# Delta rule: the second batch element's triangular systems are solved inside the mixing stage

**Profiler page.** The page is one execution under the profiler, slowest core; times in us unless marked ns, Lnnn a source line. Parts: engine busy times, 40 slices in busy tenths (PEclk is TensorE's granted clock), DMA queues, the critical chain, the costliest instruction groups (busy, mean ns, idle before and its releaser), DMA issues. The chain is left out here.

```text
span 4189.8 us, 115443 instructions
## 1 busy us (share of the span) xinstructions
PE 3488.6 (83%) x41173; PEld 1836.4 (44%) x41175; DVE 2471.7 (59%) x5229; ACT 2102.0 (50%) x4024; POOL 1172.5 (28%) x2400
## 2 busy tenths in 40 slices
PE   8699999999999999760888966632779699898999
PEld 5223222232222232250655643522667566544678
DVE  7788888888888888672212257465245432235433
ACT  2488888888888888630433423311600122354332
POOL 1222222222222222026347852701633233110000
PEclk9799999999999999985999988555955699899999
DMA  1000000000000000733575533344722200233353
GB/s 54 7 6 6 6 6 6 7 6 7 6 6 7 6 6 6 263 111 121 163 233 172 164 105 137 113 148 149 253 66 74 80 10 0 101 130 130 115 184 124
DMA packets 274341, 345.03 MB, mean 82 GB/s; under 512 B 36768, under 2 KB 185248, under 8 KB 274208
## 3 DMA queue, kind: packets, MB, share of 16 engines
q1 hardware_dynamic: 237840, 288.88, 21.3%
q0 software_dynamic: 15888, 46.16, 3.6%
q10 hardware_dynamic: 20480, 8.40, 0.7%
HBM read 198.11 MB, written 135.79 MB: 80 GB/s over the span
## 5 line engine op out<-in xcount | busy, mean ns | idle before, releaser
L945 DVE TENSOR_REDUCE att_maxes<-att_ps_m 128x1 f32<-128x512 f32 x2048 | 1308.0, 685 | 231.5 <-PE att_ps_m L789 224.1
L900 ACT ACTIVATE att_prob<-att_ps_s 128x512 f32<-128x512 f32 x2048 | 1105.6, 599 | 222.8 <-PE att_ps_s L799 210.2
L799 PE MATMUL att_ps_s<-att_q_t,att_k_t 99*128 99x512 bf16 x2048 | 687.2, 386 | 8.7 <-ACT att_prob L900 7.9
L810 PE MATMUL att_ps_o<-att_prob,att_v_h 128*32 128x512 f32 x4096 | 546.3, 605 | 0.7 <-ACT att_prob L900 0.7
L787 PE MATMUL att_ps_m<-att_k_t,att_q_t 48*128 48x512 bf16 x1024 | 399.0, 390 | 16.2 <-DVE att_maxes L945 11.5
L789 PE MATMUL att_ps_m<-z_sb 48*128 48x512 bf16 x1024 | 399.5, 390 | 0.0
L787 PEld LDWEIGHTS att_ps_m<-att_k_t,att_q_t 48*128 48x128 bf16 x1024 | 94.6, 92 | 610.2 <-DVE att_maxes L945 508.1
L698 POOL CAST att_max_parts<-att_neg_max 128x4 bf16<-128x4 f32 x128 | 24.8, 194 | 1154.7 <-DVE att_neg_max L952 1154.7
L1574 DVE TENSOR_TENSOR experts_h<-experts_gs,experts_ps_g 128x128 f32<-128x128 f32 x192 | 55.2, 288 | 425.7 <-ACT experts_gs L1555 425.7
L799 PEld LDWEIGHTS att_ps_s<-att_q_t,att_k_t 99*128 99x128 bf16 x2048 | 157.7, 96 | 281.3 <-ACT att_prob L900 134.5
L1527 PE MATMUL experts_ps_g<-w_gu,experts_x_t 128*128 x768 | 220.3, 410 | 34.2 <-issue 19.8
(11 more groups left out here) (359 smaller groups left out, 6344.3 us busy)
## 6 DMA issues: line engine op xcount, KB each, us to landing
xf_t<-logits_t SPq DMA_DIRECT2D x16, 2048.0 KB, 8.4
slots_x<-zeros SPq DMA_DIRECT2D x97, 256.0 KB, 3.2
experts_xs<-slots_x SPq DMA_DIRECT2D x48, 512.0 KB
slots_y<-experts_y SPq DMA_DIRECT2D x48, 512.0 KB
logits_t<-sstat_logit SPq DMA_DIRECT2D x64, 256.0 KB
proj<-comb_pr SPq DMA_DIRECT2D x8, 1600.0 KB
mix_pr<-proj SPq DMA_DIRECT2D x32, 400.0 KB
gram_qk_in<-proj SPq DMA_DIRECT2D x32, 256.0 KB
```

What stands on the lines that cost most here:

```text
L799: pe.matmul(ps_s[bank(p, i)][:, :], k_t[0:ROWS, p, tile * P:(tile + 1) * P], q_t[0:ROWS, p, chunk * W:(chunk + 1) * W], start=True, stop=T ...
L810: mm = pe.matmul(ps_o[i * VW:(i + 1) * VW, :], v_h[:, p, group * GK + i, :], prob[:, (j * GK + i) % (RING * GK), :], start=(group == 0), s ...
L900: nc.scalar.activation(prob[:, i % (RING * GK), :], ps_s[bank(p, i)][:, :], ACT.Exp, scale=SCALE).then_inc(expd.sem, 1)
L945: v.tensor_reduce(maxes[:, p, tile, c:c + 1], ps_m[bank(p, i)][:, :], X, ALU.max).then_inc(reduced.sem, 1)
```

**Starting point.**

| what | value |
| --- | --- |
| time, median of three runs | 4191.81 us |
| time of the profiled execution | 4191.53 us |
| its span in the profile | 4189.8 us |
| PE busy | 3488.6 us (83%) |
| DVE busy | 2471.7 us (59%) |
| ACT busy | 2102.0 us (50%) |
| POOL busy | 1172.5 us (28%) |

**Reference program.**

```
def _gdn(x, Wq, Wk, Wv, Wb, Wg, Wo, bo):          # B, S, H, Dh = 2, 2048, 16, 16 here
    q = (x @ Wq).reshape(B, S, H, Dh) * Dh ** (-0.5)
    k = (x @ Wk).reshape(B, S, H, Dh); k = k / (norm(k) + 1e-06)
    v = (x @ Wv).reshape(B, S, H, Dh)
    beta = sigmoid(x @ Wb); g = sigmoid(x @ Wg)
    def step(Sst, inp):                            # for every token t, per head
        Sst = Sst * g_t
        kS = einsum('bhk,bhkv->bhv', k_t, Sst)
        Sst = Sst + b_t * einsum('bhk,bhv->bhkv', k_t, v_t - kS)
        o_t = einsum('bhk,bhkv->bhv', q_t, Sst)
```

**Patch.**

`phase_lanes` is gone. Its work is done in `phase_mix` by VectorE, in place in `gains` instead of in `t_t`: rounds 0 and 1 before the first tile, rounds 2 and 3 in pieces, one of them ahead of the first tile and one after the copies of each tile. The sizes of the pieces are budgets in microseconds, `AHEAD` and `BESIDE`, charged by a figure that stands beside each operation. SP issues the loads of `gram` and the stores of weights and inverses between the loads and stores of the tiles, and VectorE's and SP's loops over the tiles are written out. The buffers `decay` and `gains`, once they are stored, take the two halves of `w_q`.

```diff
-def phase_lanes(nc, sems, gram, decay, gains, t_p):
...
-def phase_mix(nc, sems, proj, t_p, factors, halves, w_q, gam_col, u_o, k_end, ident):
+def phase_mix(nc, sems, proj, gram, decay, gains, t_p, factors, halves, w_q, gam_col, u_o, k_end, ident):
     LOADS = 4
     HALF = H // 2
+    LAG = 5
+    ROUNDS = 2 * B
+    FACTORS = CL - 1
+    ROUND = CL + FACTORS + 2 * (CL - 2) + FACTORS
+    AHEAD, BESIDE = 10.0, 4.0
     with Phase(nc, "mix", sems) as ph:
+        g_in = ph.sb("g_in", [P, CL, 2, 2, LW // 2])
+        prod = ph.sb("prod", [P, (CL // 2) * HR * (CL // 2)])
...
+            def rows(y, r):
+                return y[r // 2 * S:(r // 2 + 1) * S]
+
+            def load_gram(r):
+                if r:
+                    sp.wait_ge(weighed, 2 * r)
+                sp.dma_start(g_in[:, :, :, :, :].rearrange("q t r a x -> q t (r a x)"),
+                             rows(gram, r).rearrange("(n t) c -> n t c", t=CL)[:, :, r % 2 * 2 * LW:(r % 2 + 1) * 2 * LW]).then_inc(gram_in, 16)
+
+            def weights_of(r):
+                return rows(t_p, r).rearrange("(n t) a r x -> n t a r x", t=CL)
+
+            def store_weighed(r):
+                sp.wait_ge(weighed, 2 * r + 2)
+                sp.dma_start(weights_of(r)[:, :, 1, r % 2, :], decay[:, r].rearrange("q j h t -> q j (h t)")).then_inc(p_stored[r // 2], 16)
+
+            def store_solved(r):
+                sp.wait_ge(solved, ROUND * (r + 1))
+                sp.dma_start(weights_of(r)[:, :, 0, r % 2, :], gains[:, r].rearrange("q j h t -> q j (h t)")).then_inc(t_stored[r // 2], 16)
+
+            load_gram(0)
...
-            staged(sp, NT, load, idle, idle, idle, idle, store, unroll=LOADS)
+            load_gram(1)
+            store_weighed(0)
+            store_solved(0)
+            load_gram(2)
+            store_weighed(1)
+            store_solved(1)
+            for t in range(NT + LAG):
+                if t % (NT // B) == 0 and t < NT:
+                    b = t // (NT // B)
+                    if b:
+                        store_weighed(3)
+                        store_solved(3)
+                    sp.wait_ge(p_stored[b], 32)
+                    sp.wait_ge(t_stored[b], 32)
+                if t < NT:
+                    load(t, t % LOADS)
+                if t == LOADS - 1:
+                    load_gram(3)
+                    store_weighed(2)
+                if t == 3 * LOADS:
+                    store_solved(2)
+                if t >= LAG:
+                    store(t - LAG, (t - LAG) % LOADS)
...
-                    nc.scalar.copy(w_q[:, half, bass.ds(t * CPT, CPT), :, :],
+                    nc.scalar.copy(w_q[half][:, bass.ds(t * CPT, CPT), :, :],
...
+            def solve(r):
+                v.wait_ge(gram_in, 16 * (r + 1))
+                for a, scale in ((0, gains), (1, decay)):
+                    two = scale[:, r].rearrange("q j (r h) t -> q j r (h t)", r=2)
+                    v.tensor_tensor(two, g_in[:, :, :, a, :], two, ALU.mult).then_inc(weighed, 1)
+                    yield 2.3
+                v.wait_ge(weighed, 2 * r + 2)
+                for j in range(CL):
+                    v.memset(gains[:, r, j, :, j], 1.0).then_inc(solved, 1)
+                    yield 0.1
+                for j in range(CL - 1):
+                    below = gains[:, r, j + 1:CL, :, j].rearrange("q t h -> q h t")
+                    v.tensor_scalar(gains[:, r, j, :, j + 1:CL], below, -1.0, None, ALU.mult).then_inc(solved, 1)
+                    yield 0.2
+                for j in range(1, CL - 1):
+                    done = ROUND * r + CL + FACTORS + 2 * (j - 1)
+                    below = gains[:, r, j + 1:CL, :, j].rearrange("q t h -> q h t").unsqueeze(1).to_broadcast([P, j, HR, CL - 1 - j])
+                    terms = prod[:, 0:j * HR * (CL - 1 - j)].rearrange("q (i h t) -> q i h t", i=j, h=HR)
+                    v.wait_ge(solved, done)
+                    v.tensor_tensor(terms, gains[:, r, 0:j, :, j:j + 1].to_broadcast([P, j, HR, CL - 1 - j]), below,
+                                    ALU.mult).then_inc(solved, 1)
+                    yield 0.5
+                    v.wait_ge(solved, done + 1)
+                    v.tensor_tensor(gains[:, r, 0:j, :, j + 1:CL], gains[:, r, 0:j, :, j + 1:CL], terms,
+                                    ALU.subtract).then_inc(solved, 1)
+                    yield 0.5
+                v.wait_ge(solved, ROUND * (r + 1) - FACTORS)
+                for j in range(1, CL):
+                    v.memset(gains[:, r, j, :, 0:j], 0.0).then_inc(solved, 1)
+                    yield 0.1
+
+            def advance(rounds, us):
+                for took in rounds:
+                    us -= took
+                    if us <= 0:
+                        return
...
-            staged(v, NT, keep_u, keep_y, unroll=LOADS)
+            for r in range(ROUNDS // 2):
+                for took in solve(r):
+                    pass
+            later = itertools.chain(solve(ROUNDS - 2), solve(ROUNDS - 1))
+            advance(later, AHEAD)
+            for t in range(NT + 1):
+                if t < NT:
+                    keep_u(t, t % LOADS)
+                if t:
+                    keep_y(t - 1, (t - 1) % LOADS)
+                advance(later, BESIDE)
...
-            with ExitStack() as lanes:
-                decay = held(lanes, "decay", [P, 2 * B, CL, HR, CL])
-                gains = held(lanes, "gains", [P, 2 * B, CL, HR, CL])
-                phase_gram(nc, layer, proj, gram, factors, decay, gains, halves, ident)
-                phase_lanes(nc, layer, gram, decay, gains, t_p)
-            w_q = held(ctx, "w_q", [P, KD, NC, 2, CL])
             gam_col = held(ctx, "gam_col", [P, KD, NC])
-            phase_mix(nc, layer, proj, t_p, factors, halves, w_q, gam_col, u_o, k_end, ident)
+            decay = held(ctx, "decay", [P, 2 * B, CL, HR, CL])
+            gains = held(ctx, "gains", [P, 2 * B, CL, HR, CL])
+            w_q = [x[:, :, :, :, :].rearrange("q r j h t -> q (r j h t)").rearrange("q (n a t) -> q n a t", a=2, t=CL)
+                   for x in (decay, gains)]
+            phase_gram(nc, layer, proj, gram, factors, decay, gains, halves, ident)
+            phase_mix(nc, layer, proj, gram, decay, gains, t_p, factors, halves, w_q, gam_col, u_o, k_end, ident)
```

More of the change, by code:

```diff
@@ L1 @@
+import itertools
 from contextlib import ExitStack
@@ L2159, in phase_mix @@
         gate = ph.sem("gate")
+        gram_in = ph.sem("gram_in")
+        weighed = ph.sem("weighed")
+        solved = ph.sem("solved")
+        p_stored = [ph.sem(f"p_stored{b}") for b in range(B)]
+        t_stored = [ph.sem(f"t_stored{b}") for b in range(B)]
         ends_in = ph.sem("ends_in")
@@ L2453, in fetch @@
                     own = bass.ds(t * CB + b * NCB, CB)
-                    pool.tensor_copy(w[:, p, s, :, :], w_q[:, half, own, :, :].rearrange("q n a t -> q n (a t)")).then_inc(fetched.sem, 1)
+                    pool.tensor_copy(w[:, p, s, :, :], w_q[half][:, own, :, :].rearrange("q n a t -> q n (a t)")).then_inc(fetched.sem, 1)
                     pool.tensor_tensor(fade[:, p, s, :, :], eye[:, :].unsqueeze(1).to_broadcast([P, CB, 32]),
```

**After the run.** Run time stayed within half a per cent, down by 0.41%.

| | before | after |
| --- | --- | --- |
| time, median of five runs | 4193.47 us | 4177.57 us |
| ratio, 95% interval | | 0.9959, 0.9948 to 0.9969 |
| profiled execution, and its span | 4191.53, 4189.8 us | 4180.13, 4178.3 us |

The kernel became 16 us faster, 13 to 22 us by the interval. 34 us were predicted, and 4177.57 lies just above the range.

The account below looks back on a forecast made before the run. The prediction saw two serial stages: VectorE alone solving four rounds, then mixing with VectorE mostly idle. Gains of 49 and 1 us less losses of 9 and 7 gave 34 us, hence 4158 us, range 4146 to 4177.

Parts of the forecast that it names:

- 9 us were put down for them: Tiles beside the pieces: four or five tiles after the first five or six lose 2 us each, 9 us in all.
- 49 us plus 1 for the clearing and a stage boundary: Serial stretch: rounds 2 and 3 leave it, 48.9 us; second tile's clearing and one boundary go, net of memsets 1 us.
- some 6 us: Mixing: a tile with a piece takes some 6 us, about 5 of piece and 1.2 of the tile's own VectorE work.
- are slower than that anyway: Start of mixing: the first five or six tiles already take longer than some 6 us, so no loss was counted there.
- The other way that the prediction saw: Mixing: each tile pays its piece in full (40 us), TensorE at half clock some 12 us longer; 4200 us; chance of slower 0.04.
- 7 us were predicted: Before tile 16's load: the last 2 MB of moved stores must land first, about 7 us.
- and not 5: Mixing: some 5 MB of loads and stores move into a stage that moves 287 GB/s in its even part.

**Why the prediction failed in size.**

The change brought 16 us (ratio 0.9959, 0.9948 to 0.9969) because taking half of the solving off the serial stretch starts the mixing 46.4 us earlier, and the mixing itself becomes 27.1 us longer. The direction was as predicted, and so was the kind of loss; but the sum had 50 us won and 16 given back, and the step that failed is the price of the pieces of solving that VectorE works beside the tiles: 9 us were put down for them, but from the first load to tile 12, where they stand, 18.7 were lost, and leaving the elimination out of them gave 14.5 back. Step by step, where a tile's time is the start of VectorE's last copy of it:

- **What is taken off the serial stretch.** The prediction had 49 us plus 1 for the clearing and a stage boundary; 46.4 were measured. The clearing was never on the path: before, VectorE waited another 3.9 us for its first load when it was done, and the first weighing began 12.9 us after the last store of the stage ahead, now 13.3. The boundary gave 1.3 us, from 7.0 to 5.7 between the last round and the first load of a tile. But a round in place took 26.1 us instead of 24.4, with the memsets that write ones and zeros back: 3.5 us for the two rounds that stayed.
- **The pieces beside the tiles.** The 9 us were four or five tiles at "some 6 us" each, 2 us longer than otherwise, and nothing for the first five or six, which "are slower than that anyway". Against the kernel before, 7.9 us were lost from the first load to tile 5, where the prediction had nothing, and 10.8 from tile 5 to 12. A piece delays the slow first tiles as well: tiles 0 to 5 took 35.9 us instead of 30.8. Tiles 4 to 8 came 7.1 us apart on average instead of 3.6. With the 28 products and 28 subtractions of rounds 2 and 3 left out, the way from the first load to tile 12 fell by 14.5 us, and the kernel took 4162.43 us. The prediction also took the operations' durations from a stage in which GpSimd was idle. Beside the tiles, products took 0.87 us on average against 0.71 in rounds 0 and 1, subtractions 0.66 against 0.50, and GpSimd's 0.62 us operations 0.87 to 1.07, while TensorE waited up to 4.1 us a tile for VectorE's result. The other way that the prediction saw, each tile paying its piece in full (40 us), did not come either.
- **How much of that is blocking.** With the second factor and the product of each operation in one small tile, tiles 0 to 12 took 69.5 us with that tile in SBUF and 64.5 with it in PSUM; same operations, same pieces. So about 5 us are the two engines holding each other up, for operations as short as these, with what follows from it for the clock (mean 0.72 with SBUF, 0.78 with PSUM). The Trainium skill, "SBUF — State Buffer", section "Who interferes with whom", says that a VectorE instruction with two SBUF inputs contends with a GpSimd instruction that reads SBUF, and one with at most one SBUF input, outside the two-port modes, does not. The traces agree: in the two groups of GpSimd that met no weighing, an operation took 0.62 to 0.63 us with the tile in PSUM and 0.80 to 0.83 with it in SBUF. The rest of the 14.5 us, some 9.5, was not taken apart further: it holds the length and place of the pieces, which VectorE finishes before the next tile's copies, and whatever the lower clock costs by itself. That it is near the 9 us predicted is chance, as those left out the first tiles.
- **What the elimination does not explain.** Without it 4.2 us still remained between the first load and tile 12. Their cause is open. In that run VectorE waited 6.33 us for the load of the last round's products in front of tile 0's last copy, which the changed kernel does not, and this alone may be the 4.2 us. In the changed kernel the load of `gram` (2 MB) and a store of 1 MB stand in front of the load of tile 4: issuing that load took SP 5.8 us, where before no issue of that line took above 0.4, and the DMA engines were busy 0.99 of that stretch. That these transfers cost the tiles anything was not tested alone.
- **The stores before tile 16.** 7 us were predicted and 8.3 measured, as a hole of 12.1 us between tiles 12 and 13. The prediction counted bytes; but with the stores of round 3 issued earlier the hole closed to 4.1 us, 3.3 us came back one tile earlier, and the kernel took 4170.4 us. (The traffic moved into the stage is 6 MB, a load of 2 and four stores of 1, and not 5; no term of the sum used that figure.)

Added up: 46.4 - 18.7 - 8.3 = 19.4 us in the stage, in place of 50 - 9 - 7 = 34. Of what is missing, 3.6 us are the serial stretch, 9.7 the way to tile 12 with the pieces, and 1.3 the stores; of the 19.4 the kernel's medians show 16.

One thing the prediction did not ask: what interleaving is worth against doing the same work ahead of the tiles in the same block. With all four rounds ahead the kernel took 4180.61 us (ratio 0.9966, 0.9953 to 0.9979), so 13 of the 16 us came without any interleaving; the two intervals overlap, though the stage was 8 us longer than with it. The serial solving then still hides something: loads, scaling and the first products of the tiles run under it, where before the refill of the mixing, 18.8 us of waiting on VectorE, came after it. Interleaving takes 29.3 us off the way from the first load to tile 0 and pays 22.1 of them back as longer tiles.

**What to carry to other kernels.**

An engine's idle time in a pipelined stage is not free room, and a stretch that is slow anyway is not free either: price a piece by how long it holds the next tile's step in that engine's in-order queue, and take durations from a stretch in which the neighbours run too. Ask first what removing the boundary between two stages gives without any interleaving, as it may be most of the gain. When a store feeds a later load of the same stage, issue it as soon as its data is there, not in front of the wait.

**What the runs showed of the hardware.**

A GpSimd operation that meets a VectorE operation of two SBUF operands can take about as long as the two one after the other. In the changed kernel one that otherwise takes 0.62 us takes 2.72 beside a weighing of 2.23 us:

```profile
2889.18 2.72 POOL L2222 TENSOR_TENSOR mix_k_v<-mix_pr,mix_b_gam 128x256 f32<-128x256 f32 x1
2889.20 2.23 DVE L2322 TENSOR_TENSOR gains<-mix_g_in,gains 128x2048 f32<-128x2048 f32 x1
```

VectorE can be the one that waits, and with one operand only. Fourteen negations (L2330) took 1.88 us while GpSimd was idle and 4.03 beside its operations, which kept 0.62 to 0.72 us; they are the same in the runs with PSUM and with SBUF, so the 5 us between those do not contain them. Why one operand in SBUF makes these wait, and the products and subtractions with the tile in PSUM not, no run here shows.

```profile
2845.43 1.88 DVE L2330 TENSOR_SCALAR gains<-gains 128x112 f32<-128x112 f32 x14
...
2896.79 4.03 DVE L2330 TENSOR_SCALAR gains<-gains 128x112 f32<-128x112 f32 x14
```

TensorE's granted clock was at its upper level, 2.4 GHz, for most of the time between 2880 and 2900 (mean 0.83), and then lower again: 0.77 and 0.72 in the next two stretches of 20 us, with 128 small matmuls in 1.28 us at 2886.9 and in 1.93 us at 2905.2. In between, TensorE had begun to wait for VectorE in each tile, 0.7 to 2.2 us. Between tiles 0 and 12 the mean was 0.72 after, 0.81 before, 0.82 without the elimination and 0.87 with all rounds ahead. What that costs by itself was not measured.
